# A graph network's dense groups: later square roots, y and norm, and the youngest group first on PE and ACT

## The chip, the cores and the metric

The kernel runs on one core of a Trainium2 chip. The metric is the device time of one execution in microseconds (us), lower being better. The kernel before takes 936.71 us, the median of three runs (935.76 to 937.23).

## The reference

```python
def _layernorm(x, axis=-1, eps=1e-05): ...            # (x - mean) / sqrt(var + eps)
# x (50000, 128) f32; src, dst: 12500 edges, sorted by dst
# layer 0
m     = relu(concat(x[src], x[dst]) @ W_edge + b_edge)
neigh = segment_sum(m, dst)
out0  = relu(((1 + eps) * x + neigh) @ W1 + b1) @ W2 + b2
x = _layernorm(x + out0)
# layer 1: three graph convolutions
graph_conv(h) = segment_sum(((h * deg_out**-0.5) @ W)[src], dst) * deg_in**-0.5 + b
y = relu(graph_conv(relu(graph_conv(relu(graph_conv(x))))))
x = _layernorm(x + y)
```

The three convolutions have weights and biases of their own (C1, C2, C3 in the kernel). Most of the 50000 nodes have no incoming edge. For these, layer 1 adds only a row that is the same for all of them, so that the output of such a node depends on its own row of x alone.

## The kernel before, in words

The work has two parts that run side by side.

**Tiles.** The 12500 edges are 98 tiles of 128 (T = 98). They pass through four phases: `edge`, `conv1`, `conv2`, `conv3`. GpSimd (POOL) gathers the rows of a tile by indirect DMA (L790), up to 14 tiles ahead of the matmul that frees the buffer. In a conv phase PE multiplies by the matrix of equal destinations (stage A, L579), DVE takes the sum over into aggT (A_out, L598), PE multiplies by the weights (B, L588 and L589), and in conv1 and conv2 ACT applies the relu into uo (L632), which SP stores (L648). ACT also scales a matrix in conv1 (L626). The gathers of the next phase read what this phase has stored, so they start only when every store of the phase has landed (`all_stored`). At the very end the results of the edge tiles are put into the output by POOL (L816), behind the dense groups that cover the same rows.

**Dense groups.** All 50000 rows are also computed as if they had no edge, in 131 groups of 384 rows, each as three sets of 128. The stages of a group are: T, three transposes (L365); T_out, ACT adds a bias into drT (L392); H, a matmul (L371); H_out, ACT relu into dhT (L397); O, six matmuls of which each is two instructions (L381, L383); stats1 and var1 on DVE (L419, L424); sd1, a square root on ACT (L401); rsd1, its reciprocal on DVE (L428); y, on DVE (dcov L433, three zout L436, dvar L441); sd2 (ACT, L405); rsd2 (DVE, L445); norm, three scalings on ACT (L411); the store on SP (L458). drT and dhT have two buffers each: T_out and H_out of group m wait until O of group m-2 has finished (`wait(act, S("d_o"), m - 1)`). O of a group waits until y of the last group that used its output bank has been read (`wait(pe, S("d_y"), before_in(g, "O"))`). There are two such banks, so this is group m-2, until the tiles are done. For the groups that start from step T + 4 of conv3 on ("alone", from group 81) there are four, and two banks each for T and for H.

**Order.** No scheduler runs: `steps` (L662) writes the order of each engine's queue out by hand. It walks through a list of steps; each phase has T steps, and some more to drain (12 behind edge, 12 behind conv1 and conv2, 120 behind conv3). `TILE` and `DENSE` say at which offset, in steps, a stage lies behind the start of its tile or group. Within a step an engine issues first its tile stages, then the dense stages, going through the groups from the oldest to the youngest; the stages in `SECOND` (y, var1 and norm among them) follow in a second half of the step. `dense_starts` (L69) starts a group every second step while a phase drains and all through the end of conv3 ("spacing 2"), 26 groups in the 98 steps of conv1 and of conv2 (19 times four steps apart and otherwise three), and 8 in those of conv3. Groups 0 to 6 start while edge drains, 33 to 38 while conv1 does, 65 to 70 while conv2 does, and from group 79 on behind conv3. Each engine works its queue off in order.

Of the kernel before, what the change touches and what calls it, by code (L numbers as in the profile page):

```python
# [9 lines left out]
T = -(-E // P)  # L10
# [13 lines left out]
GROUPS = -(-N // G)  # L24
# [15 lines left out]
CONV = {"scale": 0, "A": 1, "A_out": 2, "B": 3, "relu": 4, "store": 4}  # L40
CONV3 = {"yd": 0, "A": 1, "A_out": 2, "B": 3, "add": 4, "stats": 5, "var": 5, "sd": 6, "rsd": 7, "shift": 7, "norm": 8}
TILE = {"edge": EDGE, "conv1": CONV, "conv2": CONV, "conv3": CONV3}
DENSE = {"T": 0, "T_out": 1, "H": 2, "H_out": 3, "O": 4, "stats1": 5, "var1": 5, "sd1": 6, "rsd1": 7, "y": 7,
         "sd2": 8, "rsd2": 9, "norm": 10, "store": 11}
SECOND = {"var", "shift", "var1", "y", "norm"}
LOAD_AHEAD = 3

# [15 lines left out]
def step_list():  # L63
    return [(q, t) for q in PHASES for t in range(T + DRAIN[q] + GAP[q])]


def dense_starts():

    at, starts = 0, []  # L69
    for q, t in step_list():  # L70
        if q == "edge":
            new = t >= T and t % 2 == 0
        elif t >= T:
            new = t % 2 == 0
        else:
            new = (t + 2) * BETWEEN[q] // T != (t + 1) * BETWEEN[q] // T
        if new and len(starts) < GROUPS:
            starts.append(at)
        at += 1
    assert len(starts) == GROUPS  # L80
    return starts
# [8 lines left out]
def build(nc, x, src, dst, W_edge, b_edge, W1, b1, W2, b2, eps, C1, c1, C2, c2, C3, c3, out):  # L90
# [3 lines left out]
    with ctx:  # L94
# [234 lines left out]
        STARTS = dense_starts()  # L329
# [125 lines left out]
        def dense_sp(sp, g, stg):  # L455
            if stg == "store":
                sp.wait_ge(S("d_z"), g.m + 1)
                sp.dma_start(g.dram(out), zout[0:g.p, g.zs, 0:g.r * D]).then_inc(d_out[g.zs], 16)  # L458
                if g.m >= BEHIND:
                    dense_landed(sp, g.m - BEHIND)  # L460
# [195 lines left out]
        def tile_stage(eng, fns, q, n, stg):  # L656
            if q == "edge":
                fns[0](eng, n, stg)
            else:
                fns[1](eng, int(q[4]), n, stg)  # L660

        def steps(eng, fns, prep=lambda t: None, prep_first=lambda t: None):  # L662

            for at, (q, t) in enumerate(step_list()):
                if q == "edge":
                    prep_first(t)
                for second in (False, True):
                    for stg, off in sorted(TILE[q].items(), key=lambda kv: -kv[1]):  # L670
                        if (stg in SECOND) == second and 0 <= t - off < T:
                            tile_stage(eng, fns, q, t - off, stg)
                    if q == "edge" and not second:
                        prep(t)
                    for m, start in enumerate(STARTS):
                        for stg, off in DENSE.items():
                            if start + off == at and (stg in SECOND) == second:
                                fns[2](eng, Group(m), stg)

        block = ctx.enter_context(nc.Block())  # L680
# [2 lines left out]
        def _(sp):  # L683
# [59 lines left out]
            for at, (q, t) in enumerate(step_list()):  # L743
# [12 lines left out]
                for m, start in enumerate(STARTS):  # L756
                    if start + DENSE["store"] == at:
                        dense_sp(sp, Group(m), "store")
# [283 lines left out]
        @block.scalar  # L1042
        def _(act):
            act.wait_ge(S("v_reach"), 1)

            def prep(t):
                for n in looks_of(t):
                    act.wait_ge(s_look, n + 1)
                    wait(act, s_looked, n - SLOTS + 1)


                    nc.scalar.activation(looked[:, n % SLOTS, 0:P + 1], look_bank(n)[:, 0:P + 1], ACT.Relu,
                                         scale=-float(LO - 1), bias=reach[:, n:n + 1]).then_inc(S("a_looked"), 1)
                if t == T + 5:
                    act.wait_ge(S("v_deg"), 1)
                    nc.scalar.activation(deg[:, :], deg[:, :], ACT.Sqrt)
                    nc.scalar.activation(deg_out[:, :], deg_out[:, :], ACT.Sqrt).then_inc(s_root, 1)

            steps(act, (edge_act, conv_act, dense_act), prep)

        @block.tensor
        def _(pe):
            pe.wait_ge(s_iota, 3)
            pe.wait_ge(s_padded, 1)
            for a in range(3):
                last = nc.tensor.transpose(pX[:, a * T:(a + 1) * T], rows[:, a, :], ident[0:T, 0:T])
            last.then_inc(s_pe, 1)
            pe.wait_ge(S("v_idx"), 1)
            nc.tensor.matmul(pM[:, 0:T], last_row[:, :], cols[:, 1, :], start=True, stop=True)
            nc.tensor.matmul(pM[:, T:2 * T], first_row[:, :], cols[:, 1, :], start=True, stop=True).then_inc(s_pe, 1)  # L1070
            pe.wait_ge(S("v_bias"), 1)
            nc.tensor.matmul(hist[0:T, :], zeros[:, 0:T], zeros[:, :], start=True, stop=False)

            def prep(t):
                if t == 3:
                    pe.wait_ge(s_srt, 80)
                    nc.tensor.transpose(dX[:, 0:T], rows[:, 3, :], ident[0:T, 0:T]).then_inc(s_pe, 1)
                for n in hists_of(t - 1):
                    pe.wait_ge(s_hot, n + 1)
                    for a in range(2):  # L1080
                        last = nc.tensor.matmul(hist[0:T, a * LO:(a + 1) * LO], hot_hi[:, n % HOTS, a * T:(a + 1) * T],
                                                hot_lo[:, n % HOTS, :], start=False, stop=False)
                    last.then_inc(s_hist, 1)
                if t == HIST_END:
                    nc.tensor.matmul(hist[0:T, :], zeros[:, 0:T], zeros[:, :], start=False, stop=True).then_inc(s_pe, 1)
                for n in looks_of(t):
                    i, cs = n // BODY, slice(n % BODY * P, (n % BODY + 1) * P)
                    pe.wait_ge(s_above, 2 * i + (1 if n % BODY < BODY // 2 else 2))
                    wait(pe, s_looked, n - LOOKS + 1)
                    nc.tensor.matmul(look_bank(n), above[i % 2][:, cs], step_lo[:, :], start=True, stop=False)  # L1090
                    nc.tensor.matmul(look_bank(n), above[i % 2][:, cs], step_hi[:, :], start=False, stop=True
                                     ).then_inc(s_look, 1)
                for n in picks_of(t):
                    i, cs = n // BODY, slice(n % BODY * P, (n % BODY + 1) * P)
                    pe.wait_ge(s_athi, 2 * i + 2)
                    if n == 0:
                        pe.wait_ge(S("v_tab"), 1)
                    wait(pe, s_picked, n - n % PICK_STEP)
                    for h in range(2):
                        for p_ in range(2):  # L1100
                            last = nc.tensor.matmul(pick_bank(n), at_hi[i % 2][:, h, cs],  # L1101
                                                    tab_p[:, p_, h * LO:(h + 1) * LO],
                                                    start=(h == 0 and p_ == 0), stop=(h == 1 and p_ == 1))
                    last.then_inc(S("p_picked"), 1)
                if t == CONST_AT:
                    pe.wait_ge(s_picked, T)
                    pe.wait_ge(s_ci, 1)
                    nc.tensor.matmul(end_bank[:, 0:1], W1e[:, :], b2c[:, :], start=True, stop=True
                                     ).then_inc(S("p_b1d"), 1)
                if t == T:  # L1110
                    pe.wait_ge(S("v_same"), T)
                    pe.wait_ge(s_picked, T)
                    pe.wait_ge(S("v_b1d"), 1)
                    pe.wait_ge(S("v_kc"), 1)
                    nc.tensor.matmul(end_bank[0:T, 0:P], own[:, :], last_row[:, :], start=True, stop=True)
                    nc.tensor.matmul(end_bank[0:T, P:2 * P], own[:, :], first_row[:, :], start=True, stop=True
                                     ).then_inc(s_pe, 1)
                if t == T + 2:
                    pe.wait_ge(S("v_ends"), 1)
                    pe.wait_ge(S("g_runs"), 1)  # L1120
                    for a in range(2):
                        last = nc.tensor.matmul(end_bank[:, 2 * P + a * T:2 * P + (a + 1) * T], ends[:, a, :],
                                                runs[:, a, :], start=True, stop=True)
                    last.then_inc(s_pe, 1)

            steps(pe, (edge_pe, conv_pe, dense_pe), prep)


_INS = ["x", "src", "dst", "L0_gnn_W_edge", "L0_gnn_b_edge", "L0_gnn_W1", "L0_gnn_b1", "L0_gnn_W2", "L0_gnn_b2",
# [19 lines left out]
```

## Time and profile before

| | |
|---|---|
| median of three runs | 936.71 us |
| the profiled execution | 936.75 us |
| its span, first to last instruction | 935.0 us |
| PE matmul busy | 815.8 us (87%) |
| DVE busy | 749.4 us (80%) |
| ACT busy | 660.4 us (71%) |
| POOL busy | 570.9 us (61%) |
| the chain of work that ended last, by engine | PE 73%, DVE 13%, ACT 5%, the rest 9% |
| moved by DMA | 137.94 MB, 148 GB/s |

Times in the profile count from the start of the span. The phases lie about so: edge to 345, conv1 from 365 to 488, conv2 from 506 to 624, conv3 from 642 to 757, dense groups alone to 916, and the last indirect stores. A row of the timeline gives start, duration, engine, line, operation and, in brackets, how long the engine had been idle and who released it; rows of several instructions are merged, and "x2" counts them.

### The profile page before, as it was taken

What the parts mean: (1) busy time and instruction counts of PE and PEld (TensorE: products, weight loads), DVE (VectorE), ACT (ScalarE), POOL (GpSimd) and SP (SyncE); (2) the same over time, 40 slices, a digit from 0 to 9 for tenths busy, and PEclk for the clock granted to TensorE, in tenths of its full rate; (3) what the DMA queues carried; (4) which work ended last, traced back from release to release, by engine and by line L of the source; (5) the groups of instructions that cost most, each with busy time, mean ns of one, the idle gap of its engine ahead of it and who ended that gap; (6) DMA issues with size and microseconds to landing.
All of it is one profiled execution on the core that took longest, in us unless ns stands there. A gap on an engine that the chain in (4) does not pass through costs nothing.

```text
span 935.0 us, 23988 instructions
## 1 busy us (share of the span) xinstructions
PE 815.8 (87%) x6260; PEld 720.3 (77%) x6260; DVE 749.4 (80%) x4295; ACT 660.4 (71%) x2096; POOL 570.9 (61%) x605
## 2 busy tenths in 40 slices
PE   0799999999999978999998999997888788888880
PEld 0698988999999976888886989986776666666660
DVE  3799999999999987767776777768999777777770
ACT  0366767777777878888886677676777678888871
POOL 3776666666666205777736777737777777774132
PEclk9999999999999999999999999999889999999995
DMA  2534444444453235666655676665554445555431
GB/s 73 162 91 142 119 134 129 137 131 138 126 159 98 64 108 152 188 199 192 187 171 160 196 210 196 192 181 164 149 146 128 144 129 181 182 183 166 146 107 41
DMA packets 119303, 137.94 MB, mean 148 GB/s; under 512 B 21264, under 2 KB 107501, under 8 KB 119172
## 3 DMA queue, kind: packets, MB, share of 16 engines
q1 hardware_dynamic: 100356, 98.57, 33.4%
q0 software_dynamic: 18816, 37.85, 15.7%
q8 instruction: 55, 0.90, 0.4%
q14 instruction: 76, 0.62, 0.2%
HBM read 79.09 MB, written 57.97 MB: 147 GB/s over the span
## 4 chain that ended last, share of the span: by engine, by line
PE 73%; DVE 13%; ACT 5%; issue 3%; DMA 2%; POOL 1%; SPq 1%; ACTq 0%; DVEq 0%; POOLq 0%
PE bank L381 12%; PE bank L383 9%; PE bank L371 7%; PE bank L589 7%; PE bank L579 6%; PE bank L1101 5%; PE bank L501 4%; PE bank L492 4%; ACT dhT L397 3%; PE bank L479 2%; DVE zout L436 2%; PE bank L365 2%; PE bank L493 2%; PE bank L486 2%; PE bank L480 2%
## 5 line engine op out<-in xcount | busy, mean ns | idle before, releaser
L790 POOL DMA_INDIRECT gx<-in_x,idx x196 | 194.4, 992 | 101.5 <-DVE res L543 62.3
L790 POOL DMA_INDIRECT gx<-u_dram,idx x196 | 184.9, 944 | 90.3 <-issue 46.8
L381 PE MATMUL bank<-Ix,drT 128*128 128x129 f32 (+1 forms) x784 | 159.8, 286 | 33.0 <-ACT dhT L397 18.4
L381 PEld LDWEIGHTS bank<-Ix,drT 128*128 128x128 f32 (+1 forms) x784 | 118.3, 191 | 50.6 <-ACT dhT L397 46.2
L419 DVE BATCH_NORM_STATS2 dst<-bank 128x6 f32<-128x128 f32 x392 | 90.5, 286 | 77.9 <-PE bank L383 77.0
L383 PE MATMUL bank<-W2x,dhT 128*128 128x129 f32 (+1 forms) x784 | 151.6, 275 | 0.0
L816 POOL DMA_INDIRECT out<-same,idx x98 | 96.3, 983 | 74.7 <-SPq L465 46.9
L790 POOL DMA_INDIRECT gx<-y_dram,idx x98 | 92.5, 944 | 74.0 <-DMA y_dram<-yo 44.4
L411 ACT ACTIVATE zout<-zout,drs 128x128 f32<-128x128 f32 x392 | 126.9, 388 | 0.0
L579 PE MATMUL bank<-same,gx 128*128 128x128 f32 x588 | 118.9, 286 | 3.9 <-DMA gx<-u_dram,idx 3.9
L598 DVE SCALAR_TENSOR_TENSOR aggT<-cont,aggT,bank 128x128 f32<-128x128 bf16 x294 | 99.2, 337 | 25.5 <-PE bank L579 20.2
L383 PEld LDWEIGHTS bank<-W2x,dhT 128*128 128x128 f32 (+1 forms) x784 | 118.9, 192 | 0.0
L397 ACT ACTIVATE dhT<-bank,b1d 128x384 f32<-128x384 f32 x131 | 75.2, 574 | 53.8 <-PE bank L371 53.1
L436 DVE SCALAR_TENSOR_TENSOR zout<-bank,drs,kc 128x128 f32<-128x128 f32 x392 | 112.5, 342 | 0.0
L371 PE MATMUL bank<-drT,W1e 128*128 128x384 f32 (+1 forms) x262 | 105.9, 486 | 0.0
L579 PEld LDWEIGHTS bank<-same,gx 128*128 128x128 f32 x588 | 94.0, 201 | 5.8 <-DMA gx<-u_dram,idx 4.9
L392 ACT ACTIVATE drT<-bank,b2c 128x384 f32<-128x384 f32 x131 | 75.0, 573 | 24.2 <-PE bank L365 24.0
L527 ACT ACTIVATE yo<-res,shift,rs 128x128 f32<-128x128 f32 x196 | 85.4, 488 | 0.0
L588 PE MATMUL bank<-bsplit,ones 96*128 96x128 bf16 x294 | 67.0, 228 | 20.1 <-DVE aggT L598 15.8
L518 ACT ACTIVATE hT<-bank,b1c 128x256 f32<-128x256 f32 x98 | 45.6, 465 | 32.4 <-PE bank L493 32.3
L365 PEld LDWEIGHTS bank<-ident,xin 128*128 128x128 f32 x392 | 50.5, 144 | 22.2 <-issue 13.1
L365 PE MATMUL bank<-ident,xin 128*128 128x128 f32 x392 | 65.5, 277 | 0.0
(215 smaller groups left out, 2178.9 us busy)
## 6 DMA issues: line engine op xcount, KB each, us to landing
xin<-in_x SPq DMA_DIRECT2D x130, 192.0 KB, 2.8
out<-zout SPq DMA_DIRECT2D x130, 192.0 KB
y_dram<-yo SPq DMA_DIRECT2D x98, 128.0 KB
u_dram<-uo SPq DMA_DIRECT2D x196, 64.0 KB
dst_bc<-ids_dram SPq DMA_DIRECT2D x7, 896.0 KB, 7.5
yd<-y_dram SPq DMA_DIRECT2D x98, 64.0 KB
src_bc<-ids_dram SPq DMA_DIRECT2D x7, 686.0 KB
gx<-in_x,idx POOLq DMA_INDIRECT x196
```

The source lines that it names most:

```text
L365: last = nc.tensor.transpose(g.into[:, k * w:(k + 1) * w], xin[0:w, g.xs, k * D:(k + 1) * D], ident[0:w, 0:w])
L371: nc.tensor.matmul(g.mid[:, 0:r * w], W1e[:, :], drT[:, b, 0:r * w], start=True, stop=True).then_inc(S("d_h"), 1)
L381: nc.tensor.matmul(g.out[0:w, k * DC:(k + 1) * DC], drT[:, b, k * w:(k + 1) * w], Ix[:, :], start=True, stop=False)
L383: last = nc.tensor.matmul(g.out[0:w, k * DC:(k + 1) * DC], dhT[:, b, k * w:(k + 1) * w], W2x[:, :], start=False, stop=True)
L397: nc.scalar.activation(dhT[:, b, 0:r * w], g.mid[:, 0:r * w], ACT.Relu, bias=b1d[:, 0:1]).then_inc(S("d_h_out"), 1)
L411: last = nc.scalar.activation(row, row, ACT.Identity, scale=drs2[0:w, s, k:k + 1])
L419: last = nc.vector.bn_stats(dst1[0:w, s, k, :], g.out[0:w, k * DC:k * DC + D])
L436: last = nc.vector.scalar_tensor_tensor(zout[0:w, s, k * D:(k + 1) * D], g.out[0:w, k * DC:k * DC + D], drs[0:w, s, k:k + 1], kc[0:w, :], ...
L579: nc.tensor.matmul((pX, pS)[b][:, 0:P], gx[:, n % BODY, 0, :], col(same, n), start=True, stop=True).then_inc(S("c_a"), 1)
L598: nc.vector.scalar_tensor_tensor(aggT[:, b, :], col(cont, n), aggT[:, 1 - b, P - 1:P], (pX, pS)[b][:, 0:P], ALU.mult, ALU.add).then_inc(S( ...
L790: return nc.gpsimd.indirect_dma_start(to, None, table, bass.IndirectOffsetOnAxis(ap=idx[:, column, n:n + 1], axis=0))
L816: nc.gpsimd.indirect_dma_start(out, bass.IndirectOffsetOnAxis(ap=idx[:, O_I, n:n + 1], axis=0), col(same, n), None, bounds_check=N - 1, oo ...
```

## The change

The table of offsets moves sd1 from 6 to 7, rsd1 and y from 7 to 8, sd2 from 8 to 9, rsd2 from 9 to 10, norm from 10 to 11 and the store from 11 to 12. T, T_out, H, H_out, O, stats1 and var1 stay. And on PE and ACT, not on DVE, the dense stages of a step are issued from the youngest group to the oldest.

```diff
-DENSE = {"T": 0, "T_out": 1, "H": 2, "H_out": 3, "O": 4, "stats1": 5, "var1": 5, "sd1": 6, "rsd1": 7, "y": 7,
-         "sd2": 8, "rsd2": 9, "norm": 10, "store": 11}
+DENSE = {"T": 0, "T_out": 1, "H": 2, "H_out": 3, "O": 4, "stats1": 5, "var1": 5, "sd1": 7, "rsd1": 8, "y": 8,
+         "sd2": 9, "rsd2": 10, "norm": 11, "store": 12}
...
-        def steps(eng, fns, prep=lambda t: None, prep_first=lambda t: None):
+        def steps(eng, fns, prep=lambda t: None, prep_first=lambda t: None, newest_first=False):
...
-                    for m, start in enumerate(STARTS):
+                    for m in reversed(range(GROUPS)) if newest_first else range(GROUPS):
                         for stg, off in DENSE.items():
-                            if start + off == at and (stg in SECOND) == second:
+                            if STARTS[m] + off == at and (stg in SECOND) == second:
                                 fns[2](eng, Group(m), stg)
...
-            steps(act, (edge_act, conv_act, dense_act), prep)
+            steps(act, (edge_act, conv_act, dense_act), prep, newest_first=True)
...
-            steps(pe, (edge_pe, conv_pe, dense_pe), prep)
+            steps(pe, (edge_pe, conv_pe, dense_pe), prep, newest_first=True)
```

## Rows read from the trace of the kernel before

**Rows 1.** The page: the granted clock of PE, in 40 slices of 23.4 us

```profile
PEclk9999999999999999999999999999889999999995
```

**Rows 2.** Timeline of POOL: first gather of conv2, of conv3; last gather of conv3

```profile
493.93 0.94 POOL L790 DMA_INDIRECT gx<-u_dram,idx  x1 [15.85 <-DMA u_dram<-uo]
...
629.61 0.94 POOL L790 DMA_INDIRECT gx<-u_dram,idx  x1 [13.63 <-DMA u_dram<-uo]
...
752.34 0.94 POOL L790 DMA_INDIRECT gx<-u_dram,idx  x1 [0.30 <-issue]
```

**Rows 3.** Timeline of PE: first and last stage A of conv1, conv2; first of conv3

```profile
364.53 0.61 PE L579 MATMUL bank<-same,gx 128*128 128x128 f32 x4
...
486.14 0.39 PE L579 MATMUL bank<-same,gx 128*128 128x128 f32 x2
...
506.07 0.61 PE L579 MATMUL bank<-same,gx 128*128 128x128 f32 x4
...
621.93 0.39 PE L579 MATMUL bank<-same,gx 128*128 128x128 f32 x2
...
641.86 0.61 PE L579 MATMUL bank<-same,gx 128*128 128x128 f32 x4
```

**Rows 4.** The page's groups: stage A, with what ended its idle time

```profile
L579 PE MATMUL bank<-same,gx 128*128 128x128 f32 x588 | 118.9, 286 | 3.9 <-DMA gx<-u_dram,idx 3.9
```

**Rows 5.** Chain of waits, groups alone: first and last H of 48

```profile
768.34 0.66 PE bank L371 x2
...
905.73 0.66 PE bank L371 x2
```

**Rows 6.** Timeline of all engines, groups alone, one turn of the loop

```profile
784.27 0.49 PE L381 MATMUL bank<-Ix,drT 128*128 128x129 f32 x2 [0.34 <-ACT dhT L397]
...
785.49 0.39 PE L383 MATMUL bank<-W2x,dhT 128*128 128x129 f32 x2
...
785.71 0.81 PE L371 MATMUL bank<-drT,W1e 128*128 128x384 f32 x2
...
786.56 0.58 ACT L397 ACTIVATE dhT<-bank,b1d 128x384 f32<-128x384 f32 x1 [0.54 <-PE bank L371]
...
787.04 0.57 ACT L392 ACTIVATE drT<-bank,b2c 128x384 f32<-128x384 f32 x1
...
787.20 0.49 PE L381 MATMUL bank<-Ix,drT 128*128 128x129 f32 x2 [0.34 <-ACT dhT L397]
...
787.55 0.30 ACT L405 ACTIVATE dsd<-dvar,epsk 128x3 f32<-128x3 f32 x1
...
787.77 0.30 ACT L401 ACTIVATE dsd<-dmv,epsc 128x3 f32<-128x3 f32 x1
...
787.88 0.18 DVE L445 RECIPROCAL drs<-dsd 128x3 f32<-128x3 f32 x1
```

**Rows 7.** Timeline of all engines, drain behind edge, one turn of the loop

```profile
357.51 0.69 DVE L419 BATCH_NORM_STATS2 dst<-bank 128x6 f32<-128x128 f32 x3 [0.93 <-PE bank L383]
...
358.18 0.86 DVE L436 SCALAR_TENSOR_TENSOR zout<-bank,drs,kc 128x128 f32<-128x128 f32 x3
...
359.18 0.46 PE L381 MATMUL bank<-Ix,drT 128*128 128x129 f32 x2 [0.74 <-DVE zout L436]
...
360.80 0.69 DVE L419 BATCH_NORM_STATS2 dst<-bank 128x6 f32<-128x128 f32 x3 [0.93 <-PE bank L383]
```

**Rows 8.** Timeline of DVE, conv1: rsd1 of a group and its y

```profile
374.73 0.17 DVE L428 RECIPROCAL drs<-dsd 128x3 f32<-128x3 f32 x1
...
375.00 0.86 DVE L436 SCALAR_TENSOR_TENSOR zout<-bank,drs,kc 128x128 f32<-128x128 f32 x3
```

**Rows 9.** Timeline of all engines, conv1: a norm, H_out, and the O behind it

```profile
435.59 0.98 ACT L411 ACTIVATE zout<-zout,drs 128x128 f32<-128x128 f32 x3
...
436.91 0.57 ACT L397 ACTIVATE dhT<-bank,b1d 128x384 f32<-128x384 f32 x1
...
437.54 0.49 PE L381 MATMUL bank<-Ix,drT 128*128 128x129 f32 x2
```

## The prediction, made before the changed kernel was run

> **What bounds the kernel now.** I read the page first: the chain that ended last runs mostly over PE, and the granted clock is high but for two slices in conv3 [rows 1]. Then the timelines of POOL and PE, to see who leads in which phase. The first gather of conv2 is issued at 493.93, once conv1's stores have landed, and PE reaches its first stage A at 506.07 [rows 2, 3]. The data has long been there: PE is still busy with the queue of the drain, the dense groups 33 to 38. The same holds for conv3, 629.61 against 641.86. PE waits for a gather in 3.9 us of the whole run [rows 4]. So conv1 and conv2 are bound by PE's queue: 121.6 and 115.9 us from first to last A [rows 3]. Only conv3 catches up with its gathers, near its end: the last one is issued at 752.34, 122.7 after the first [rows 2]. After it stand the groups alone, 48 of them at (905.73 - 768.34) / 47 = 2.92 us [rows 5].
>
> There are two loops with spacing 2, and they decide the matter.
>
> *Alone:* H starts at 785.71, ends at 786.52, H_out runs from 786.56 to 787.14, O starts at 787.20 after a stall of 0.34, and from O's start to the next H are 1.44 (784.27 to 785.71) [rows 6]. 0.81 + 0.04 + 0.58 + 0.05 + 1.44 = 2.92, the period.
>
> *Drains:* stats starts at 357.51, y at 358.18, ends at 359.04, O that waited for that bank starts at 359.18, and the next stats at 360.80 [rows 7]: 3.29 a group. O of group m-1 waits for y of m-3, queued behind stats of m-2.
>
> **The change, part by part.**
>
> *Groups alone.* PE issues T(m), H(m-1), O(m-2) now, in this order. O no longer follows its H_out closely, so that stall goes. What is late next is T_out(m): drT has two buffers, so it waits until O(m-2) is done, which is now last in PE's step, and H(m) comes only one T behind. The new loop is O(m-2), T_out(m), H(m), O(m-1). O without a stall takes 1.50 from its start to its end (785.88 - 784.27 = 1.61, less 0.11 for the stalled first pair, 0.49 against 0.39 [rows 6]); then 0.04, T_out 0.57, 0.05, and H 0.66 [rows 5] plus 0.11, as it is H now that starts after a stall. Sum 2.93 against 2.92: **no gain**, 0 us over 48 groups (bounds -1.5 and +1). ACT needs some 2.4 of it: 0.48 + 0.48 + 0.22 + 0.22 [rows 6] + 0.98 [rows 9].
>
> The 0.11 is what PE loses since the weights are loaded only after the wait. The Trainium skill (TensorE: Matmul & The Clock Gate, "Part 3: Packing small matmuls — row/col tiling") says that PE can pull a weight load ahead of matmuls in flight. If it did so past the wait for T_out, the loop would be 2.82, and the total some 5 us lower, about 939.5; the longer first pair behind each wait speaks against it.
>
> *Drains.* With y at offset 8, y(m-3) lies in the same step as O(m-1), which needs its bank, and it needs sd1(m-3), which ACT issues behind T_out(m) and H_out(m-1); T_out(m) waits for O(m-2). From the end of O(m-2): 0.04; T_out 0.48, H_out 0.48 and sd1 0.22 in ACT's queue, sd2 0.30 to its end; 0.03 to rsd2 on DVE [rows 6]; 0.09 for rsd2 (0.18 at most, its own duration); 0.27 from rsd1 to y and 0.86 for y [rows 8]; 0.14 to O's start (359.04 to 359.18), and 1.59 to its end [rows 7]. Sum 4.50 against 3.29: +1.2 a group. The first in a drain has no sd2 ahead (+0.9), the last no T_out (+0.9).
> - Behind edge, groups 2 to 6: 0.9 + 3 x 1.2 + 0.9 = 5.4, less 0.33 as T(7) now fills part of a wait: **+5.1** at conv1's start (bounds 3 and 6.5).
> - Behind conv1: group 33 waits for y(31), now behind stats(32), and for a T_out: +1.4. Groups 34 to 38 as above: **+6.5** (4 and 8).
> - Behind conv2: the same 6.5, but conv3 had slack. PE's lag behind the gathers falls from 12.3 (641.86 - 629.61) to about 3 by the last quarter; the extra lag goes on shrinking over the last 25 tiles by perhaps 0.13 each: **+3.3** left (0 and 6.5).
> - At conv3's end, groups 80 and 81 are tied so (81 takes a bank that 79 had): 0.9 + 1.2 = **+2.1**.
>
> *conv1 and conv2.* Spacing is 4 or 3 steps there, so no O waits for y. Norm now falls into the step of H_out, behind it, instead of one ahead. Before, a norm of 0.98 at 435.59 pushes the relu of the edge tile and then H_out to 436.91, so that it ends at 437.48 and O's first pair at 437.54 takes 0.49 [rows 9]; B waits for that relu as well. conv2 has the same PE work without the scaling on ACT and is 5.7 us shorter [rows 3]. I take these 5.7 as the stall in conv1 and add half of 26 x 0.11 for O's stalled starts: **-7.0** (0 and -8.5); and **-1.7** in conv2 (+1 and -2.6). T ahead of O in the steps of PE that have both delays stats by 0.33; nothing waits for that.
>
> *Queues.* The store moves with norm, so SP waits for it as long as before, and one step later; behind it there are loads of x, asked for three groups ahead, and stores of u: hidden. POOL's last puts follow the last stores. At the end the chain of the last group has DVE's backlog shared out better: **-0.5** (-1.5 and +1). No instruction or byte is added.
>
> Sum: 5.1 - 7.0 + 6.5 - 1.7 + 3.3 + 2.1 + 0 - 0.5 = +7.8. The profiled execution took 936.75, so 944.55; the median lies 0.04 lower: **944.5 us**, slower by 0.8%.
>
> **Rivals.**
>
> *The stall vanishes (faster).* If T_out(m) did not bind, for instance if H(m) found its drT ready, the loop alone would go down to ACT's 2.4: 48 x 0.5 = -24, and the total would be about 920. For it: H_out's stall is the one that the profile names, and it is gone for sure. Against it: the wait on d_o stands in front of T_out, and its sum is 2.93 from measured pieces. Chance 0.10.
>
> *The drains hold (faster).* If y(m-3) reached DVE before O(m-2) ended, the drains would stay at 3.29, and only -7.0 - 1.7 would be left: 928. It decides at sd1 standing behind T_out in ACT's queue; only if that T_out came free early would it be so. Chance 0.05.
>
> *The gains and losses cancel.* The extra lag of each drain is worked off where gathers bound, conv3 absorbs all of 6.5 and the drains cost their lower bounds: 3 - 8.5 + 4 - 2.6 + 0 + 2 = -2, up to +2. Chance 0.13.
>
> *The clock falls (much slower).* PE's idle time in a drain grows from 1.0 of 3.29 to 2.2 of 4.5. The granted clock is lower in two slices of conv3, where PE waits for DVE [rows 1]. If it fell from 2.4 to 1.2 GHz in the drains, O would take 1.33 more, some 15 times: +20, about 964. The Trainium skill (TensorE: Matmul & The Clock Gate, "Part 1: The HAM clock gate") states that the low rate is the default and that activity keeps it away. Against it: the slices of the present drains show 9. Chance 0.07.
>
> **Numbers.** The forecast has 0.65, the rest as above. A measurement of this kernel can tell about 0.2% from no change, 934.8 to 938.6. Slower: 0.65 + 0.07, and part of the cancelling case, 0.73; same 0.11; faster 0.16. The terms' bounds give some 937 to 949.5 for the forecast; the range takes in most of the cancelling case: 936 to 950, and leaves out the two fast rivals and the clock.
>
> **What would show it.** Right: alone, a period of 2.9 with PE's stall now ahead of H (L371), released by ACT's drT (L392); in the drains, O every 4.5 us, still released by zout, with rsd waiting for dsd on DVE; first A of conv1 at about 369; first to last A of conv1 near 115; lag at the start of conv2 near 17. Wrong: a period alone of 2.6 or less, drains of 3.3, or conv1 no shorter than 121.

## The result, and the profile after

The changed kernel takes **958.85 us** (median of 4 runs, 957.63 to 961.39) against 936.58 for the kernel before beside it: 1.0242 times, with a 95% interval of 1.022 to 1.0264. The forecast had the sign, with 944.5 us; the size is off by 14 us, and the range of 936 to 950 does not reach it. The profiled execution spans 959.7 us against 935.0; it is the slowest of the four, 2.5 us above the median, so the profile misses the forecast by more than the median does. One of six executions of e4 took 1187.61 us at a mean granted clock of 0.66, against 0.97 to 0.99 in all others; e4's median below counts it, its ratio does not.

The granted clock of PE in 40 slices, as in [rows 1]:

```profile
PEclk9999999999999999999997999999999989999995
```

A slice in the drain behind conv1 now shows 7. The page's groups for H, T_out and stage A:

```profile
L371 PE MATMUL bank<-drT,W1e 128*128 128x384 f32 (+1 forms) x262 | 113.8, 516 | 24.9 <-ACT drT L392 19.9
L392 ACT ACTIVATE drT<-bank,b2c 128x384 f32<-128x384 f32 x131 | 75.4, 576 | 77.0 <-PE bank L383 71.2
...
L579 PE MATMUL bank<-same,gx 128*128 128x128 f32 x588 | 115.3, 279 | 2.8 <-DMA gx<-u_dram,idx 2.6
L579 PEld LDWEIGHTS bank<-same,gx 128*128 128x128 f32 x588 | 90.1, 194 | 3.9 <-DMA gx<-u_dram,idx 3.9
```

The stall now stands ahead of H, and T_out waits for the end of O for 71 us of the run. Gathers are no more in the way than in [rows 4]. A drain turn behind edge, in the timelines of ACT, DVE and PE, which answers to [rows 7]:

```profile
359.27 0.58 ACT L392 ACTIVATE drT<-bank,b2c 128x384 f32<-128x384 f32 x1 [3.06 <-PE bank L383]
359.75 0.57 ACT L397 ACTIVATE dhT<-bank,b1d 128x384 f32<-128x384 f32 x1
360.21 0.29 ACT L401 ACTIVATE dsd<-dmv,epsc 128x3 f32<-128x3 f32 x1
360.40 0.29 ACT L405 ACTIVATE dsd<-dvar,epsk 128x3 f32<-128x3 f32 x1
```

```profile
360.72 0.18 DVE L445 RECIPROCAL drs<-dsd 128x3 f32<-128x3 f32 x1 [0.47 <-ACT dsd L405]
360.82 0.15 DVE L428 RECIPROCAL drs<-dsd 128x3 f32<-128x3 f32 x1
361.00 0.16 DVE L433 SCALAR_TENSOR_TENSOR dcov<-drs,bank 128x3 f32<-128x3 f32 x1
361.07 0.86 DVE L436 SCALAR_TENSOR_TENSOR zout<-bank,drs,kc 128x128 f32<-128x128 f32 x3
```

```profile
359.99 0.52 PE L365 MATMUL bank<-ident,xin 128*128 128x128 f32 x3 [0.82 <-ACT drT L392]
360.46 0.88 PE L371 MATMUL bank<-drT,W1e 128*128 128x384 f32 x2
362.08 0.46 PE L381 MATMUL bank<-Ix,drT 128*128 128x129 f32 x2 [0.73 <-DVE zout L436]
```

The chain reads as forecast: T_out at 359.27, H_out, both square roots, both reciprocals, y until 361.93, O at 362.08. The O before it starts at 357.59 (not shown): 4.49 us a group, forecast 4.50. One turn of the groups alone, timeline of all engines, which answers to [rows 6]:

```profile
795.90 0.39 PE L383 MATMUL bank<-W2x,dhT 128*128 128x129 f32 x2
...
796.12 0.49 PE L365 MATMUL bank<-ident,xin 128*128 128x128 f32 x3
...
796.32 0.69 DVE L419 BATCH_NORM_STATS2 dst<-bank 128x6 f32<-128x128 f32 x3 [0.19 <-PE bank L383]
796.38 0.58 ACT L392 ACTIVATE drT<-bank,b2c 128x384 f32<-128x384 f32 x1 [0.69 <-PE bank L383]
...
797.02 0.91 PE L371 MATMUL bank<-drT,W1e 128*128 128x384 f32 x2 [0.40 <-ACT drT L392]
```

O ends at 796.29, T_out follows at 796.38, and H, 0.06 behind T_out's end, at 797.02. The H before it starts at 794.03, so the turn is 2.99.

The table divides the run at the first matmul of O of some groups; O(7) is that of group 7. "Forecast" are the terms of the prediction. The sums are those of the profiled executions, and the sum of the changes is made before rounding.

| stretch | before | after | change | forecast |
|---|---|---|---|---|
| start to O(7): edge and its drain | 371.37 | 376.00 | +4.6 | +5.1 |
| O(7) to O(31): conv1 | 112.99 | 110.42 | -2.6 | -7.0 |
| O(31) to O(39): drain behind conv1 | 28.43 | 37.56 | +9.1 | +6.5 |
| O(39) to O(63): conv2 | 107.46 | 109.59 | +2.1 | -1.7 |
| O(63) to O(82): drain behind conv2, conv3 | 149.40 | 158.24 | +8.8 | +5.4 |
| O(82) to O(128): alone | 134.47 | 137.18 | +2.7 | 0 |
| O(128) to the end | 30.9 | 30.7 | -0.2 | -0.5 |
| sum | | | +24.6 | +7.8 |

Half of the miss, 8.2 of 16.8 us, lies in conv1 and conv2. There the interval from O to O should be 4.55 us where groups start four steps apart; it is 4.55 now, but every group that follows a spacing of three comes 5.10 behind. Timelines of DVE, ACT and PE at such a place in conv1:

```profile
454.18 0.17 DVE L428 RECIPROCAL drs<-dsd 128x3 f32<-128x3 f32 x1
455.58 0.69 DVE L419 BATCH_NORM_STATS2 dst<-bank 128x6 f32<-128x128 f32 x3 [1.23 <-PE bank L383]
456.20 0.14 DVE L433 SCALAR_TENSOR_TENSOR dcov<-drs,bank 128x3 f32<-128x3 f32 x1
456.25 0.86 DVE L436 SCALAR_TENSOR_TENSOR zout<-bank,drs,kc 128x128 f32<-128x128 f32 x3
457.03 0.15 DVE L441 TENSOR_TENSOR dvar<-dcov,drs 128x3 f32<-128x3 f32 x1
```

```profile
457.21 0.30 ACT L405 ACTIVATE dsd<-dvar,epsk 128x3 f32<-128x3 f32 x1 [0.73 <-DVE dvar L441]
457.42 0.26 ACT L632 ACTIVATE uo<-bank 128x128 f32<-128x128 f32 x1
```

```profile
453.71 0.49 PE L365 MATMUL bank<-ident,xin 128*128 128x128 f32 x3
454.04 0.39 PE L381 MATMUL bank<-Ix,drT 128*128 128x129 f32 x2
...
457.69 0.23 PE L588 MATMUL bank<-bsplit,ones 96*128 96x128 bf16 x1 [0.38 <-DVE aggT L598]
```

y's own input, rsd1, is there at 454.35, and y starts at 456.20: stats of the younger group stands ahead of it and waits for that group's O. sd2 on ACT waits for y's dvar, the relu of the edge tile stands behind sd2, and DVE's own aggT behind y; PE stops for 0.38 at B. Such a place is new: y at offset 8 meets stats (offset 5) of a group that starts three steps later, in one step. At offset 7 it met them only at spacing 2. The new order adds to it: the next group starts four steps later, so its T shares a step with the O that stats waits for, and now goes ahead of it, at 453.71.

### The profile page after: what moved, and what is told of

Its sections match the earlier page's. It is cut to its first block, busy times and chain, and to the rows that moved or that the text cites. A ratio compares the mean times of both kernels' runs of the same rounds, so it can differ in the third digit from the quotient of the medians.

```text
span 959.7 us, 23988 instructions
## 1 busy us (share of the span) xinstructions
PE 817.1 (85%) x6260; PEld 716.1 (75%) x6260; DVE 749.2 (78%) x4295; ACT 655.4 (68%) x2096; POOL 571.3 (60%) x605
## 4 chain that ended last, share of the span: by engine, by line
PE 66%; DVE 16%; ACT 7%; issue 4%; DMA 3%; SPq 1%; POOL 1%; ACTq 0%; DVEq 0%; POOLq 0%
PE bank L381 9%; PE bank L383 9%; PE bank L371 8%; PE bank L589 5%; PE bank L1101 4%; PE bank L579 4%; PE bank L501 4%; PE bank L492 4%; ACT drT L392 3%; DVE zout L436 3%; PE bank L479 2%; PE bank L365 2%; PE bank L493 2%; PE bank L486 2%; PE bank L480 2%
## 5 line engine op out<-in xcount | busy, mean ns | idle before, releaser
L381 PE MATMUL bank<-Ix,drT 128*128 128x129 f32 (+1 forms) x784 | 155.0, 280 | 15.5 <-DVE zout L436 13.8
L381 PEld LDWEIGHTS bank<-Ix,drT 128*128 128x128 f32 (+1 forms) x784 | 124.3, 193 | 40.3 <-issue 24.2
L383 PE MATMUL bank<-W2x,dhT 128*128 128x129 f32 (+1 forms) x784 | 153.8, 278 | 0.0
L371 PE MATMUL bank<-drT,W1e 128*128 128x384 f32 (+1 forms) x262 | 113.8, 516 | 24.9 <-ACT drT L392 19.9
L383 PEld LDWEIGHTS bank<-W2x,dhT 128*128 128x128 f32 (+1 forms) x784 | 121.0, 195 | 0.0
L579 PE MATMUL bank<-same,gx 128*128 128x128 f32 x588 | 115.3, 279 | 2.8 <-DMA gx<-u_dram,idx 2.6
L579 PEld LDWEIGHTS bank<-same,gx 128*128 128x128 f32 x588 | 90.1, 194 | 3.9 <-DMA gx<-u_dram,idx 3.9
L371 PEld LDWEIGHTS bank<-drT,W1e 128*128 128x128 f32 x262 | 40.1, 193 | 39.7 <-ACT drT L392 37.6
L588 PEld LDWEIGHTS bank<-bsplit,ones 96*128 96x128 bf16 x294 | 28.9, 98 | 54.6 <-DVE aggT L598 50.7
```

Source lines behind the costliest of these rows:

```text
L371: nc.tensor.matmul(g.mid[:, 0:r * w], W1e[:, :], drT[:, b, 0:r * w], start=True, stop=True).then_inc(S("d_h"), 1)
L381: nc.tensor.matmul(g.out[0:w, k * DC:(k + 1) * DC], drT[:, b, k * w:(k + 1) * w], Ix[:, :], start=True, stop=False)
L383: last = nc.tensor.matmul(g.out[0:w, k * DC:(k + 1) * DC], dhT[:, b, k * w:(k + 1) * w], W2x[:, :], start=False, stop=True)
L579: nc.tensor.matmul((pX, pS)[b][:, 0:P], gx[:, n % BODY, 0, :], col(same, n), start=True, stop=True).then_inc(S("c_a"), 1)
L588: nc.tensor.matmul((pM, pH)[b][:, 0:D], ones96[:, :], bsplit[:, 4 + c, :], start=True, stop=False)
```

## The experiments

A time is the median of its runs, and its ratio, with a 95% interval, is against runs of the kernel before on the same chip. The runs were made on several chips, so totals of different experiments are better compared by their ratios. Diffs are against the changed kernel, shortened at "...". In kernels with a line DB = 3 (e3, e4, e6, e7, e10, e12) the line numbers are one higher. "Drains" and "alone" are the time from one group's O to the next in the middle of a drain and in the groups alone.

**e1: the offsets without the new order.** The new DENSE table, and `newest_first` left out.

```diff
-                    for m in reversed(range(GROUPS)) if newest_first else range(GROUPS):
+                    for m, start in enumerate(STARTS):
...
-            steps(act, (edge_act, conv_act, dense_act), prep, newest_first=True)
+            steps(act, (edge_act, conv_act, dense_act), prep)
...
-            steps(pe, (edge_pe, conv_pe, dense_pe), prep, newest_first=True)
+            steps(pe, (edge_pe, conv_pe, dense_pe), prep)
```

> The later offsets with the old order inside a step (oldest group first on PE and ACT). Theory (my loop sums plus what the profile after shows): T_out follows O directly no more, so the groups alone stay at 2.92 us. In the drains sd1(m-3) is ready early, and the loop is O 1.59, stats and var1 0.98 on DVE, the two reciprocals, then y and 1.3 to O: about 3.9 us a group against 3.29 before and 4.48 after. In conv1 and conv2 the groups three steps apart still have stats of the younger ahead of y of the older on DVE. Total about 948, between 943 and 953. Rival (the offsets alone cost what the change costs, the order nothing): 955 or more, drains at 4.5. Rival (the offsets cost nothing): 937.

942.53 us, 1.0043 times (1.0027 to 1.0059), just under the range expected. Drains 3.90 and alone 2.92 are as expected. conv1 takes 108.46, 4.5 less than in the kernel before, where the changed kernel gains 2.6: that gain comes with the offsets. y waits behind the younger group's stats here too: at such a place its reciprocal ends at 450.64 and it starts at 452.15. But the four intervals from one spacing of three to the next add up to 17.86 us, against 18.19 in the changed kernel (and 17.64 in e5). So 0.33 of the 0.55 us that such a place costs comes only with the new order, which fits T (0.33) ahead of O; the order on ACT differs as well, and the two were not separated.

**e2: the new order with the old offsets.**

```diff
-DENSE = {..., "sd1": 7, "rsd1": 8, "y": 8, "sd2": 9, "rsd2": 10, "norm": 11, "store": 12}
+DENSE = {..., "sd1": 6, "rsd1": 7, "y": 7, "sd2": 8, "rsd2": 9, "norm": 10, "store": 11}
```

> The new order inside a step with the old offsets. Theory: y is a step ahead of the O that needs its bank again, so the drains stay at 3.3 us a group; PE's clock stays up in them; the groups alone take 2.98 as after the change, because T_out(m) waits for O(m-2) and H(m) for T_out(m). Total 936 to 942, most likely 939. Rival (the order itself, through the wait of T_out for O, makes the drains slow): 950 or more, with 4 us a group in the drains.

949.14 us, 1.0112 times (1.0085 to 1.0138): neither the expected 936 to 942 nor the rival's 4 us in the drains. Drains are 3.52, alone 3.01. Both halves slow the kernel down, by 0.4 and 1.1%, together by 2.4%; the drains show the same, 3.29 to 3.90 by the offsets, to 3.52 by the order, to 4.48 by both.

**e3: the changed kernel with three buffers of drT and dhT.**

```diff
+DB = 3
...
-        drT = sb("drT", [P, 2, G])
-        dhT = sb("dhT", [P, 2, G])
+        drT = sb("drT", [P, DB, G])
+        dhT = sb("dhT", [P, DB, G])
...
-            w, r, m, b = g.p, g.r, g.m, g.m % 2
+            w, r, m, b = g.p, g.r, g.m, g.m % DB
...
-                wait(act, S("d_o"), m - 1)
+                wait(act, S("d_o"), m - DB + 1)
...
```

> The changed kernel with three buffers each for drT and dhT, so that T_out(m) and H_out(m) wait for O(m-3). Theory: in the groups alone the loop of O, T_out, H is broken, and ACT's own work is next: 2.4 to 2.5 us a group, 48 x 0.5 = 24 us less. In the drains sd1 no longer stands behind a waiting T_out: about 3.9 us a group, 0.5 less. Total about 928, between 922 and 936. Rival (the groups alone are bound by something else, DVE's queue or the loads): 2.9 stays, total above 945.

917.18 us, 0.9764 times (0.9738 to 0.979). The loop alone goes from 2.98 to 2.32, past what I expected, and the drains to 3.90: the wait of T_out for O was what bound the first and part of what bound the second.

**e10: the kernel before, with the third buffer alone.**

> The kernel before with nothing but three drT and dhT buffers for two. Theory (the order and the offsets only pay with a third buffer, and the third buffer only pays with them): the stall ahead of H in the alone loop is due to ACT's sd1 standing behind, not to the buffer alone, so the alone period stays at 2.7 to 2.92 and the total at 925 to 938. Rival (the buffer alone was the whole cost): alone 2.31 to 2.45, total 905 to 915, and the change would have nothing to do with the gain of e3_three_buffers.

938.92 us, 0.9991 times (0.9976 to 1.0007): nothing. Alone is 2.92 as before. Timeline of PE in e10, groups alone:

```profile
785.41 0.81 PE L372 MATMUL bank<-drT,W1e 128*128 128x384 f32 x2
786.05 0.49 PE L366 MATMUL bank<-ident,xin 128*128 128x128 f32 x3
786.89 0.49 PE L382 MATMUL bank<-Ix,drT 128*128 128x129 f32 x2 [0.34 <-ACT dhT L398]
```

The stall of [rows 6] is still ahead of O, which follows its own H_out too closely, and no buffer touches that. It is H_out that releases O, not sd1, which the expectation blamed. So the two belong together: the order takes H_out out of the loop and puts T_out's buffer in; the buffer then takes that out.

**e4: e3 with the old offsets.**

> New order, three buffers, old offsets. Theory: groups alone at 2.4 to 2.5, drains at 3.3, no loss between groups three steps apart. Total about 912, between 906 and 920, below both kernels. Rival (the later offsets are needed so that ACT's square roots wait for nothing in the short loop): groups alone at 2.7 or more, total 925 or more.

944.47 us, 1.0063 times (1.0045 to 1.008), with alone at 3.01; the rival was right. Timeline of ACT in e4, groups alone:

```profile
790.00 0.57 ACT L398 ACTIVATE dhT<-bank,b1d 128x384 f32<-128x384 f32 x1
791.53 0.30 ACT L402 ACTIVATE dsd<-dmv,epsc 128x3 f32<-128x3 f32 x1 [0.96 <-DVE dmv L425]
791.74 0.29 ACT L406 ACTIVATE dsd<-dvar,epsk 128x3 f32<-128x3 f32 x1
791.93 0.97 ACT L412 ACTIVATE zout<-zout,drs 128x128 f32<-128x128 f32 x3
792.80 0.56 ACT L393 ACTIVATE drT<-bank,b2c 128x384 f32<-128x384 f32 x1
```

sd1 waits 0.96 for var1, which DVE issues behind the y of an older group, and the younger group's T_out is queued behind that sd1. This is what the later offsets are good for.

**e5: the changed kernel with y in the first half of its step,** so that the older group's y stands ahead of the younger one's stats on DVE.

```diff
-SECOND = {"var", "shift", "var1", "y", "norm"}
+SECOND = {"var", "shift", "var1", "norm"}
```

> The changed kernel with y moved from the second half of its step to the first, so that the older group's y stands ahead of the younger group's stats on DVE. Theory (where two groups start three steps apart, y of the older waits on DVE behind the stats that wait for the younger group's O): the intervals of 5.10 us go back to about 4.55, five to six of them in each of conv1 and conv2, so about 3.3 us less in each, and the total falls by 5 to 7 us, to about 952. Drain (4.48) and alone period (2.98) stay. Rival (the 5.10 us come from DMA or POOL, not from the order on DVE): the intervals stay and the total is 957 to 961. If the clock drop of conv1's drain is no chance event, PEclk should show it here too, as the drain period is the same.

952.41 us, 1.0169 times (1.0132 to 1.0205), 6.4 us less than the changed kernel. conv1 takes 106.87 and conv2 106.93 (110.42 and 109.59 in the changed kernel), drains and alone are as they were. Timeline of DVE in e5, at the same kind of place:

```profile
451.63 0.17 DVE L428 RECIPROCAL drs<-dsd 128x3 f32<-128x3 f32 x1
451.83 0.16 DVE L433 SCALAR_TENSOR_TENSOR dcov<-drs,bank 128x3 f32<-128x3 f32 x1
451.91 0.86 DVE L436 SCALAR_TENSOR_TENSOR zout<-bank,drs,kc 128x128 f32<-128x128 f32 x3
...
453.03 0.70 DVE L419 BATCH_NORM_STATS2 dst<-bank 128x6 f32<-128x128 f32 x3 [0.20 <-PE bank L383]
```

y now starts 0.03 behind its reciprocal, and the intervals are 4.55 and 3.99 but for one of 5.02 and one of 5.15 near the start of conv1 and conv2.

**e6: e3 and e5 together.**

> Both cures: three drT and dhT buffers and y in the first half of its step. If the two costs are separate, the 3.3 us for each of conv1 and conv2 come off e3_three_buffers (917.2), so about 910.5 (907 to 914), alone period 2.31 and drains 3.9 as there. If y first only moves the wait to another engine, it stays at 915 to 920.

**907.55 us**, 0.9674 times (0.9642 to 0.9706): 9.6 us below e3 (0.9% by the ratios), where y first alone gave 6.4 (0.7%), so the two add up. Alone PE is busy all the time; windows of e6:

```profile
core 0: us, PE busy (x) PEld busy (x) DVE busy (x) ACT busy (x) POOL busy (x), PEclk, DMA share, GB/s
...
788.00:812.00 24.00, 24.00 (x180) 21.35 (x179) 22.17 (x138) 23.81 (x73) 18.21 (x20) 1.00 0.68 218
```

**e7: e6 with the old sd1, rsd1 and y** (6, 7, 7; sd2 and what follows stay).

> The changed kernel's order of PE and ACT, three buffers and y in the first half, but the old offsets (sd1 6, rsd1 7, y 7, sd2 8 becomes 9, rsd2 10, norm 11, store 12). If what the old offsets lack in e4_order_three_old_offsets is only that y stands in the second half of step 7, y first makes the alone period 2.31 to 2.4 and the drains shorter than 3.9, and the total is 895 to 905. Rival (y in the first half of step 7 waits for rsd1 and so for sd1, which PE and ACT reach a step later than the younger group's stages; the step that the change gave is needed): alone stays at 2.7 to 3.0, total 925 to 945.

907.84 us, 0.9672 times (0.9631 to 0.9714): the same total as e6, made up in another way, and neither theory's. The drains fall to 2.1 to 2.7, with one turn of 3.46 each behind conv1 and conv2, but alone is 2.53, as ACT waits 0.24 for var1 ahead of sd1 in each turn. The earlier sd1 and y suit the drains, the later ones the loop alone.

**e12: the kernel before with three buffers and y first.**

> The kernel before with three buffers and y in the first half of its step: old order and old offsets. In before's drains (groups two steps apart) y of the older group shares step 7 with the stats of the younger. Theory: y first then starts ahead of these stats, and the drains stay at 3.3 or get up to 0.5 us shorter; total 0 to 10 us below e10_before_three. Rival: y first waits on ACT's sd1, and the younger group's stats, now behind it, start later: drains 3.5 to 4, total above e10_before_three.

932.51 us, 0.9924 times (0.9901 to 0.9946). Drains 2.92 for 3.29, as expected; alone stays at 2.92. No kernel here has the third buffer and the later offsets in the old order. But e1 (offsets, old order) and e10 (buffer, old order) both keep 2.92 alone, with O behind its own H_out in the latter, so that the way from there to 2.3 needs the new order is argued from these, not shown by a run of its own.

**e8: the changed kernel with T_out's two waits exchanged.**

```diff
-                act.wait_ge(S("d_xT"), m + 1)
                 wait(act, S("d_o"), m - 1)
+                act.wait_ge(S("d_xT"), m + 1)
                 nc.scalar.activation(drT...
```

> The changed kernel with T_out's two waits exchanged: first for the O that frees the buffer, then for the transpose, so that the wait that ends last is no longer the one next to the instruction. Theory (the alone period is 2.98 and not 2.93 because of about 0.05 us between the end of O and the start of T_out that this order of the waits costs): the alone period goes to about 2.93 and the total falls by 2 to 3 us, to about 956. Rival (the 0.05 us belong to the release itself): nothing changes, 957 to 961.

956.53 us, 1.0209 times (1.0169 to 1.0248). The total cannot be told from the changed kernel's, but the loops can. Timeline of all engines in e8:

```profile
796.05 0.39 PE L383 MATMUL bank<-W2x,dhT 128*128 128x129 f32 x2
...
796.47 0.58 ACT L392 ACTIVATE drT<-bank,b2c 128x384 f32<-128x384 f32 x1 [0.63 <-PE bank L383]
796.47 0.69 DVE L419 BATCH_NORM_STATS2 dst<-bank 128x6 f32<-128x128 f32 x3 [0.19 <-PE bank L383]
```

O ends at 796.44 and T_out starts 0.03 behind, with stats; it was 0.09. Alone goes from 2.98 to 2.92 and the drains from 4.48 to 4.42. The size is as expected, but the reason was the wrong way round. In the trace of the changed kernel the wait that is written last, for O, is an instruction of its own on ACT (L269, at 796.3, 0.017 us long), and T_out carries the wait written first. In e8 T_out itself carries the wait for O, and the one for the transpose stands alone. In this profile conv1 holds one interval of 6.28 for 4.55, in which ACT waits 2.15 for a store of u; that takes back 1.7 us.

**e9: the changed kernel with filler matmuls in two drains:** three of zeros ahead of H and of O, into a bank that nobody reads then.

```diff
+        def fill(pe, m, more):
+
+            for first, count in ((35, T), (67, 2 * T)):
+                if first <= m <= first + more:
+                    pe.wait_ge(S("c_u"), count)
+                    for _ in range(3):
+                        nc.tensor.matmul(pH[:, :], zeros[:, 0:P], zeros[:, :], start=True, stop=True)
...
             if stg == "H":
+                fill(pe, m, 3)
...
             if stg == "O":
+                fill(pe, m, 2)
```

> The changed kernel with three matmuls of zeros (128x512, bf16) ahead of H and of O in the drains of conv1 and conv2, into a bank that no one reads then. They add work and leave none out. Theory (the granted clock falls in conv1's drain because TensorE is idle for over half of it): with the gaps filled the clock stays at 1.00 and the intervals of 5.5 and 5.6 us there are no longer than the others; the other intervals grow by what of the 0.65 us of a filler isn't covered by the gap, at most 0.3 us. Total 956 to 960. Rival (the drop comes from elsewhere): the clock row shows it again, intervals of 5.5 stay, total 959 to 962.

958.41 us, 1.022 times (1.0185 to 1.0256). Windows over the drain behind conv1, first the changed kernel, then e9:

```profile
core 0: us, PE busy (x) PEld busy (x) DVE busy (x) ACT busy (x) POOL busy (x), PEclk, DMA share, GB/s
500.00:506.00 6.00, 3.62 (x23) 2.39 (x21) 3.26 (x19) 2.65 (x8) 4.47 (x6) 1.00 0.39 120
506.00:512.00 6.00, 3.98 (x16) 3.12 (x16) 2.42 (x15) 2.69 (x11) 4.12 (x5) 0.65 0.27 80
512.00:518.00 6.00, 5.60 (x21) 4.08 (x20) 2.86 (x19) 2.85 (x10) 0.94 (x1) 0.50 0.36 112
```

```profile
500.00:506.00 6.00, 5.18 (x31) 3.72 (x32) 3.12 (x21) 2.80 (x10) 4.48 (x6) 1.00 0.29 92
506.00:512.00 6.00, 5.35 (x31) 3.31 (x30) 2.88 (x17) 3.67 (x13) 3.25 (x4) 1.00 0.34 101
512.00:518.00 6.00, 4.20 (x38) 3.96 (x37) 3.58 (x22) 2.82 (x10) 2.06 (x3) 1.00 0.35 102
```

PE was idle for 2.4 of the first 6 us of the changed kernel, not for over half as the expectation had it. With the filler the clock stays at 1.00, and the last two turns take 4.32 and 4.18 for 5.60 and 5.50 of the changed kernel; the filler costs 0.35 in the two turns ahead of them. The medians do not differ. And the drop is no fixed part of the kernel: the changed kernel's own drains behind edge and conv2, with the same turns, keep 1.00; e5, with the same drain, shows it (0.57 from 506 to 512), e8, with turns of 4.42, does not. So that idle PE brings it about fits, but one profile with filler and one without a drop beside it do not prove it.

## Why the forecast was wrong in size

- **Drains, by the chain T_out, H_out, sd1, sd2, y, O:** right. 4.50 forecast, 4.48 measured; +4.6 for +5.1 at conv1's start. e1 and e2 show that it takes both halves of the change.
- **conv1 -7.0 and conv2 -1.7:** this step failed. "Spacing is 4 or 3 steps there, so no O waits for y" is true of the banks, but I looked at the banks alone and did not go through DVE's queue, where y now meets the stats of the group three steps younger. That costs 3.6 and 2.7 us (e5 against the changed kernel, -6.4 us in the median). A second sentence of that term failed with it: "T ahead of O in the steps of PE that have both delays stats by 0.33; nothing waits for that". At these places y does, as the comparison with e1 shows. What else the term said holds: with y first conv1 is 6.1 us shorter than before, forecast 7.0, and conv2 0.5, forecast 1.7. The Trainium skill (TensorE: Matmul & The Clock Gate, "Architectural detail: the array is 16× 32×32, not 1× 128×128") calls the queues of ACT and DVE "strict FIFO". The trace agrees: y, whose input was there at 454.35, starts at 456.20, behind stats.
- **The conv1 drain, +6.5:** the size of the turns was right, and 2.5 of the 2.6 us too many are the clock's: (5.60 + 5.50) - (4.48 + 4.16), its last two turns less those of the drain behind conv2.
- **Drain behind conv2 and conv3, +3.3 and +2.1:** mis-sized, +8.8. The other kernels with the same offsets and order have +5.9 (e5), +6.6 (e8) and +8.0 (e9). From O(78) to O(82), the term of +2.1, the changed kernel takes 4.0 longer than the kernel before, e5 and e9 2.8: so 0.7 is the term's own, as the turns from 78 to 80 get longer too. The other 1.2 stand in one turn, O(81) to O(82), which takes 4.27 for 3.06 in e5 and e9, with the clock at 0.73 (785 to 791). Up to O(78) it is +4.8 for +3.3, against +3.1 in e5, +4.0 in e8 and +5.2 in e9; near its end the changed kernel has a gather wait of 1.84 us. These 1.5 us stay open.
- **Alone, 0:** the loop is the one forecast, O, T_out, H, O, but at 2.98 for 2.93, 46 times, +2.7. The step that was mis-sized is "0.04" from O to T_out, 0.09 in the trace; e8 shows that it hangs on the order of two waits. The bound of +1 was too narrow.
- **The rival on weight loads** (loop 2.82) is refuted: PE's weight load for H starts at 797.01, with its matmul, after T_out.
- **The clock rival** forecast +20 if every drain turn lost 1.33. It came in one drain and at one turn near 788, and cost about 2.5 and 1.2 there. That it would come in every turn or none was wrong.
- **The rivals of 920 and 928** did not come: T_out was released late, as argued. e3 shows what comes off with a third buffer: 41.3 us of the profile's span, 30.7 of them alone (137.18 - 106.53).

Together: 6.2 (DVE's queue) + 2.5 and 1.2 (clock) + 2.7 (alone) + 0.7 (O(78) to O(82)) + 1.5 (conv3, open) are 14.8 of the 16.8 us by which the profiled execution misses; the other 2 are that the gain in conv1 and conv2 was smaller than I took it for even without the queue. The median misses by 14.3; how much of the clock's share is in the other three executions is not known, as only one was profiled.

Of the signs named ahead, the turns of 4.5 and 2.9 and the stall's new place came as said, and the first A of conv1 at 368.0 (for 369); first to last A of conv1 is 120.1 for 115 (116.6 in e5), and the lag at conv2's start 21.7 for 17.

## What to carry to other kernels

When a stage is moved in a hand-written order, list for each engine and each spacing of the starts what it now shares a step with, and ask what the instruction ahead of it waits for: a bank or buffer that is free does not help an instruction that is queued behind someone else's wait. In this kernel, priority for the youngest group needed one more buffer than the order it replaced, since the consumer that frees the buffer now comes last in the step. The buffer alone gave nothing (-0.1%, not told from zero), the new order and offsets without it lost 2.4%, order and buffer without the offsets lost 0.6%, all together won 2.4%, and with y ahead of stats 3.3%.

## What the runs showed of the hardware

- **Of two waits, the one that ends last costs less when the operation itself carries it, and that is the one written first.** ACT's T_out starts 0.09 us behind O's end where the wait for O follows the wait for the transpose in the program, and 0.03 behind in e8, where it precedes it; the operation is the same. In the traces the wait written second is an instruction of its own ahead of T_out. This was measured at this one operation, in both loops.
- **The granted clock falls though PE is never idle for long.** In the changed kernel it goes to 0.50 (1.2 GHz) at about 508, behind turns in which PE stopped for 0.48 to 0.82 us at a time, twice a turn, and was busy for 3.62 of the 6 us from 500 on. The same turns behind edge and conv2 did not bring it down. The Trainium skill (TensorE: Matmul & The Clock Gate, "Part 1: The HAM clock gate") gives two states of the clock, 1.2 and 2.4 GHz. The trace agrees: H, merged from two, takes 0.81 us at one and 1.62 at the other (at 511.57), and the windows with a mean between, as 0.65, are those in which it changes.
